# A two-layer decoder on eight cores: the second layer's weights loaded right behind the first loads, two casts moved from VectorE to ScalarE, a small row loaded ahead of a large weight

## The chip, the cores and the metric

One Trainium2 chip, eight cores. Each core computes one of eight independent sequences with a program of its own; nothing passes between cores. The time is the device time in microseconds (us) of the slowest core, as the median of several executions.

## The reference

A decoder of two layers on a sequence of 100 positions and 256 channels, for eight sequences, with a context of 361 positions for each. All numbers are float32. Cut to what matters:

```
x = norm(x + attention0(x))            # channel attention over q, k, v of the normed x; adds x itself
x = norm(x + cross0(x, ctx))           # 16 heads, window of 65 keys, rotary positions, biases
x = norm(x + experts(x))               # the third norm is the one after cross0 and feeds this
x = norm(x + attention1(x))            # 8 heads, low-rank keys and values, no biases
x = norm(x + gelu(x @ ctx.T) @ ctx)
x = norm(x + r(x) * (relu(k(x))**2 @ W_v))
```

The experts: a router takes a softmax over 8 experts and keeps two for each position; every expert computes `(silu(x @ gate) * (x @ up)) @ down` with 352 hidden channels, weighed by the router; a shared expert of 704 hidden channels is added with a sigmoid gate. The kernel computes all of it densely as ten units of 352 hidden channels (eight experts and two halves of the shared one). In the kernel's numbering norm 0 is the one inside attention0, so that the norm ahead of the experts is number 2, the third.

## The kernel before

Each core keeps its whole sequence in on-chip memory; the positions (100) lie on partitions, or the channels (two chunks of 128) where a product needs them turned. There is no loop over tiles of the sequence. The work is one long order written out by hand for each engine, with semaphores between them: TensorE (PE) does products and transposes, ScalarE (ACT) and VectorE (DVE) take results out of the matmul banks, GpSimd (POOL) prepares weights, SyncE (SP) issues nearly all loads in one order.

**Start.** TensorE begins with `keep_warm(0, 9)`, nine products on zeros that feed nothing. The input x is normed (norm 0) and transposed (`to_channels(0, X[1])`) into xT. The products for q and k (`QK0`) accumulate on a bank that `row_added` started with the bias row `row_qk`: a product of `first_row` (one row of ones, the rest zero) with the row, which therefore must be zero elsewhere; VectorE clears it first (`cleared`), and SyncE waits for the clearing before it loads the row.

**Units.** Each unit's weights are one tile of 128 partitions: 1408 columns of gate and up weights (part "gu", 704 KB) and 768 columns of down weights (part "dn", 384 KB). A product in float32 of full accuracy is made from parts: `u_hi` is the weight cast to fp32r, `u_lo` the raw weight less `u_hi`, and each product is three products in fp32r (`tripled`). The cast is `split_hi` (one instruction, ScalarE or, for ("gu", 3) and ("dn", 0), VectorE); the difference is `split_lo` on VectorE or two halves on GpSimd, in the orders `ACT_HI`, `DVE_LO` and `POOL_LO`. There are six slots for ten units. `FIRST_LOADS` fills them; `RELOADED` loads units 6 to 9 into slots that came free: a "gu" part waits for `up_ps` (the up product of the unit six before), a "dn" part for `down_done`.

**Order of TensorE in the units.** In iteration u: `gate_up(u)` (12 products), `hidden_to_channels(u - 1)` (3 transposes, L555), `down(u - 2)` (9 products). `gate_up(u)` waits until both parts are split. On ScalarE iteration u is `silu(u)`, `hidden_hi(u - 1)`, then the casts of `ACT_HI[u]`; on VectorE `weighed(u)` (hid, L1070), `hidden_lo(u - 1)`, then `DVE_LO[u]`.

**Around the third norm.** ScalarE copies y2 (L830) and then the turned x2T_hi; VectorE takes statistics of y2 (L913) and x2T_lo. TensorE needs x2T_hi and x2T_lo for the router's logits and for all units. The two casts on VectorE stand between the last context of cross0 (`context_of(1)`) and the statistics. ScalarE then loads the table for silu (L843).

**Second layer's loads.** wkd, wq, wku and wvu (832 KB together) and wo (512 KB) lie in memory that qkv_w, xk_w, k1p and k1t of the first layers held before; they may be loaded once `v0_ps`, `k1_ps` and `k1_ready` are reached. SyncE issues the first four behind the reload ("gu", 9) and wo with the other inputs of the second layer (parts of cT and cN, wr, wk, wv) behind ("dn", 8). The reload ("dn", 9) is the last one.

Of the kernel before, what the change touches and what calls it, by code (L numbers as in the profile page):

```python
# [22 lines left out]
S, D = 100, 256  # L23
SK = 361
P = 128
KC = D // P
# [11 lines left out]
SLOTS = 6  # L38
# [3 lines left out]
FC = -(-SK // P)  # L42
FROWS = [min(P, SK - f * P) for f in range(FC)]
# [27 lines left out]
               ("dn", 4), ("dn", 5)]  # L71
RELOADED = [("gu", 6), ("gu", 7), ("gu", 8), ("dn", 6), ("gu", 9), ("dn", 7), ("dn", 8), ("dn", 9)]
HALVED = ("gu", 2)
L1_AFTER, L1_OUT_AFTER = ("gu", 9), ("dn", 8)

def lo_pieces(part, u):
# [19 lines left out]
def build(nc, I_, out):  # L97
    ctx = ExitStack()
    with ctx:
# [16 lines left out]
        with ExitStack() as early:  # L116
            qkv_w = sb("qkv_w", [P, KC, 3 * D], F32, early)
# [3 lines left out]
        wq = sb("wq", [P, KC, H1 * D1])  # L121
        wkd = sb("wkd", [P, KC, R1])
        wku = sb("wku", [R1, H1 * D1])
        wvu = sb("wvu", [R1, H1 * D1])
        wo = sb("wo", [P, QC, D])
# [5 lines left out]
        cT = sb("cT", [P, KC, SK])  # L131
        cN = sb("cN", [P, FC, D])
# [135 lines left out]
        def use(u):  # L268
            return u // SLOTS + 1
# [29 lines left out]
        @block.sync  # L299
        def _(sp):  # L300
            def load(dst, name, done):
                sp.dma_start(dst, I_[name]).then_inc(done, 16)

            def load_part(part, u):
                cols = COLUMNS[part]
                sp.dma_start(u_raw[u % SLOTS][:, cols], I_["units"][u, :, cols]).then_inc(ld_u[part, u % SLOTS], 16)

            load(X[0][0:S], "x", ld_x)
            sp.dma_start(qkv_w[:, 1, 0:2 * D], I_["qk_w"][:, 1]).then_inc(ld_q, 16)
            sp.wait_ge(cleared, 1)  # L310
            load(row_qk[0:1], "bias_qk", ld_bqk)
            sp.wait_ge(cleared, 2)
            load(row_all[0:1], "bias_all", ld_b)
            load(qkv_w[:, :, 2 * D:3 * D], "v_w", ld_v)
            sp.dma_start(cT[:, :, 0:S], I_["cT"][:, :, 0:S]).then_inc(ld_k, 16)
            load(xk_w[:], "xk_w", ld_k)
            load(proj_w[:], "proj_w", ld_pw)
            load(rope[:], "rope", ld_rope)
            sp.wait_ge(cleared, 3)
            load(rows[0:1], "rows", ld_rows)  # L320
            sp.dma_start(xq_w[:, :, 0:D], I_["xq_w"][:, :, 0:D]).then_inc(ld_xq, 16)
            load(xv_w[:], "xv_w", ld_xv)
            load(xo_w[:], "xo_w", ld_o)
            load(identb[:], "identb", ld_mask)
            load(maskb[0:S], "maskb", ld_mask)
            load(gate_w[:], "gate_w", ld_mask)
            for part, u in FIRST_LOADS:
                load_part(part, u)
            for part, u in RELOADED:

                if part == "gu":
                    sp.wait_ge(up_ps, u - SLOTS + 1)
                else:
                    sp.wait_ge(down_done, u - SLOTS + 1)
                load_part(part, u)
                if (part, u) == L1_AFTER:
                    sp.wait_ge(v0_ps, KC)
                    sp.wait_ge(k1_ps, KC)
                    sp.wait_ge(k1_ready, KC)
                    load(wkd[:], "wkd", ld_l1)  # L340
                    load(wq[:], "wq", ld_l1)
                    load(wku[:], "wku", ld_l1)
                    load(wvu[:], "wvu", ld_l1)
                if (part, u) == L1_OUT_AFTER:
                    load(wo[:], "wo", ld_wo)
                    sp.dma_start(cT[:, :, S:SK], I_["cT"][:, :, S:SK]).then_inc(ld_f, 16)
                    whole = FC - 1
                    sp.dma_start(cN[:, 0:whole], I_["cN"][0:whole * P].rearrange("(f p) d -> p f d", p=P)).then_inc(ld_f, 16)
                    sp.dma_start(cN[0:FROWS[-1], whole], I_["cN"][whole * P:SK]).then_inc(ld_f, 16)
                    load(wr[:], "wr", ld_r)  # L350
                    load(wk[:], "wk", ld_r)
                    load(wv[:], "wv", ld_r)
            sp.wait_ge(ln_out, NORMS)
            sp.dma_start(out, X[NORMS][0:S]).then_inc(stored, 16)
            sp.wait_ge(stored, 16)
# [4 lines left out]
        def _(pe):  # L360
# [12 lines left out]
            def to_channels(n, src, ready=None, value=0):  # L373
                pe.wait_ge(ready or ln_out, value or n + 1)
                for k in range(KC):
                    T(XT[n][k][:, 0:S], src[0:S, chunk(k)], ident[0:S, 0:S]).then_inc(xT_ps, 1)  # L376
# [4 lines left out]
            def row_added(dst, row, start):  # L381
                mm(dst, first_row[:], row, start=start, stop=False)  # L382
# [17 lines left out]
            def keep_warm(stage, count):  # L400
                for _ in range(count):
                    mm(IDLE[stage][:], warm[:].broadcast_to([P, P]), warm[:].broadcast_to([P, 512]), start=True, stop=True)  # L402

            pe.wait_ge(filled, SET_WARM)
            keep_warm(0, 9)
            pe.wait_ge(ld_c, 16)
            to_channels(0, X[1])
            pe.wait_ge(filled, SET_ONES)
            pe.wait_ge(ld_bqk, 16)  # L410
            for i in range(2):
                row_added(QK0[i][0:S, 0:D], row_qk[:, i * D:(i + 1) * D], True)
            pe.wait_ge(twice_ready, 1)
            mm(Y1[0:S, 0:D], twice[0:S], X[0][0:S], start=True, stop=False)
            pe.wait_ge(ld_q, LD_Q)
# [316 lines left out]
        def _(act):  # L732
# [13 lines left out]
            def half_split_hi(part, u, k):  # L746
                act.wait_ge(ld_u[part, u % SLOTS], 16 * use(u))
                width = (COLUMNS[part].stop - COLUMNS[part].start) // 2
                cols = slice(COLUMNS[part].start + k * width, COLUMNS[part].start + (k + 1) * width)
                A(u_hi[u % SLOTS][:, cols], u_raw[u % SLOTS][:, cols], ACT.Copy).then_inc(u_split[part, u % SLOTS], 1)  # L750
# [62 lines left out]
            def turned_copied(bank, u, ps, done):  # L813
                act.wait_ge(ps, u + 1)
                A(eT[0:S, u], group(bank[0:S, 0:QH * S]), ACT.Copy).then_inc(done, 1)
# [4 lines left out]
            exponentials(S1[2], 2, 2, s1_exp)  # L820
            exponentials(S1[3], 3, 3, s1_exp)
            half_split_hi("gu", 2, 0)
            turned_copied(E1T[3], 3, e1T_ps, e1T_act)
            for c in range(KC):
                act.wait_ge(c1T_ps, c + 1)
# [7 lines left out]
            for k in range(KC):  # L833
# [7 lines left out]
            A(gexp[:, 0:E], ROUTER[0:S, 0:E], ACT.Exp, bias=gmax[0:S, 1:2], scale=rstd[0:S, 2:3],  # L841
              accum_out=gsum[0:S]).then_inc(g_exp, 1)
            nc.scalar.preload_act_table_set("silu_and_others")  # L843

            def silu(u):
                act.wait_ge(gate_ps, u + 1)
# [62 lines left out]
        def _(dve):  # L909
# [24 lines left out]
                dve.wait_ge(ln_rs, n + 1)  # L934
                V.tensor_scalar_mul(X[n + 1][0:S], less_mean[0:S], rstd[0:S, n:n + 1]).then_inc(ln_out, 1)

            def split_hi(part, u):
                dve.wait_ge(ld_u[part, u % SLOTS], 16 * use(u))
                cols = COLUMNS[part]
                V.tensor_copy(u_hi[u % SLOTS][:, cols], u_raw[u % SLOTS][:, cols]).then_inc(u_split[part, u % SLOTS], 1)  # L940

            def chunk_copied(n, k):
                dve.wait_ge(xT_ps, KC * n + k + 1)
                V.tensor_copy(xT[:, k], XT[n][k][:, 0:S]).then_inc(xT_dve, 1)
# [81 lines left out]
                turned_copied(E1T[u], u, e1T_ps, e1T_dve)  # L1026
            context_of(0)
            context_of(1)
            split_hi("gu", 3)
            split_hi("dn", 0)  # L1030
            dve.wait_ge(y2_copied, 1)
            statistics(2)
            for k in range(KC):
# [202 lines left out]
```

## Time and profile before

| | |
|---|---|
| median of 3 runs | 106.36 us (105.26 to 107.17) |
| profiled execution | 106.1 us |
| its span, slowest core (core 2) | 104.3 us |
| spans of the eight cores | 99.7 to 104.3 us |
| TensorE busy | 90.6 us (87%) |
| VectorE, ScalarE, GpSimd busy | 59.1, 59.8, 41.1 us |
| data moved by DMA, one core | 16.74 MB |

### The profile page before, as it was taken

How to read it: one execution, taken by the hardware profiler on the slowest of the kernel's cores; microseconds unless marked ns; L12 is line 12 of the kernel's file. 1: busy time of each engine (PE TensorE's matmuls, PEld its weight loads, DVE VectorE, ACT ScalarE, POOL GpSimd, SP SyncE). 2: the span in 40 equal slices, each digit the busy share in tenths (PEclk: the TensorE clock that was granted, in tenths of full speed). 3: DMA queues.
4: the chain of work that ended last, by engine and by line, in shares of the span. 5: the costliest groups of instructions: out<-in, count | busy, mean ns of one | idle time of the engine just before them, and what ended most of it. 6: DMA issues, size and time to landing. Idle time of an engine off the chain costs nothing.

```text
span 104.3 us, 1610 instructions; the slowest of 8 cores (99.7 to 104.3 us)
## 1 busy us (share of the span) xinstructions
PE 90.6 (87%) x573; PEld 74.0 (71%) x573; DVE 59.1 (57%) x130; ACT 59.8 (57%) x131; POOL 41.1 (39%) x43
## 2 busy tenths in 40 slices
PE   6889999999983999999999999749799999995910
PEld 2266977859932999999999999639398476671800
DVE  5411534486498647598779998061232741646551
ACT  3311766979523795997988651264422721678660
POOL 2100099999998989664999000000000000000000
PEclk9999999999997559999999999995899999999999
DMA  2989999999997108879999996000000000000001
GB/s 64 169 261 308 279 280 317 311 345 327 315 307 248 48 0 272 255 203 349 268 251 252 358 315 243 29 0 0 0 0 6 0 0 0 0 0 0 0 0 39
DMA packets 7166, 16.74 MB, mean 161 GB/s; under 512 B 1248, under 2 KB 3061, under 8 KB 7160
## 3 DMA queue, kind: packets, MB, share of 16 engines
q1 hardware_dynamic: 6872, 16.32, 50.7%
q10 hardware_dynamic: 288, 0.34, 1.7%
q8 instruction: 4, 0.07, 0.2%
q14 instruction: 2, 0.02, 0.0%
HBM read 16.55 MB, written 0.10 MB: 160 GB/s over the span
## 4 chain that ended last, share of the span: by engine, by line
PE 71%; DVE 13%; issue 5%; DMA 4%; ACT 3%; SPq 1%; DVEq 0%
PE bank L366 49%; DMA row_qk<-in_bias_qk 4%; DVE u_hi L940 3%; PE bank L479 3%; PE bank L555 2%; PE bank L484 2%; DVE stats L913 2%; PE bank L379 2%; PE bank L382 2%; PE bank L641 2%; PE bank L657 1%; PE bank L667 1%; PE bank L376 1%; ACT e L810 1%; DVE x L922 1%
## 5 line engine op out<-in xcount | busy, mean ns | idle before, releaser
L724 POOL TENSOR_TENSOR u_lo<-u_raw,u_hi 128x704 fp32r<-128x704 f32 (+1 forms) x17 | 31.3, 1864 | 4.2 <-ACT u_hi L744 3.6
L744 ACT ACTIVATE u_hi<-u_raw 128x768 fp32r<-128x768 f32 (+1 forms) x17 | 17.9, 1091 | 5.3 <-DMA u_raw<-in_units 5.3
L1013 DVE TENSOR_TENSOR u_lo<-u_raw,u_hi 128x768 fp32r<-128x768 f32 (+1 forms) x11 | 15.2, 1397 | 0.0
L366 PE MATMUL bank<-u_hi,x2T_hi 128*100 128x352 f32 x40 | 14.2, 356 | 0.0
L366 PE MATMUL bank<-u_hi,x2T_lo 128*100 128x352 f32 x40 | 14.0, 349 | 0.0
L366 PE MATMUL bank<-u_lo,x2T_hi 128*100 128x352 f32 x40 | 13.9, 349 | 0.0
L402 PE MATMUL bank<-warm 128*128 128x512 bf16 x33 | 10.9, 450 | 0.9 <-POOL epsb L684 0.9
L1070 DVE SCALAR_TENSOR_TENSOR hid<-bank,wtm,sg 100x352 f32<-100x352 f32 x10 | 5.8, 579 | 8.2 <-issue 5.0
L366 PE MATMUL bank<-u_hi,hidT_hi 128*100 128x256 f32 x30 | 9.7, 322 | 0.0
L366 PE MATMUL bank<-u_hi,hidT_lo 128*100 128x256 f32 x30 | 9.1, 304 | 0.0
L366 PE MATMUL bank<-u_lo,hidT_hi 128*100 128x256 f32 x30 | 9.0, 301 | 0.0
L366 PEld LDWEIGHTS bank<-u_hi,x2T_hi 128*100 128x100 f32 x40 | 7.4, 185 | 0.1
L366 PEld LDWEIGHTS bank<-u_lo,x2T_hi 128*100 128x100 f32 x40 | 7.4, 184 | 0.1
L366 PEld LDWEIGHTS bank<-u_hi,x2T_lo 128*100 128x100 f32 x40 | 7.3, 182 | 0.1
L402 PEld LDWEIGHTS bank<-warm 128*128 128x128 bf16 x33 | 3.5, 115 | 5.0 <-issue 2.3
L855 ACT ACTIVATE hidT_hi<-bank 128x300 fp32r<-128x300 f32 x10 | 4.2, 420 | 3.8 <-PE bank L555 3.7
L849 ACT ACTIVATE sg<-bank,rstd 100x352 f32<-100x352 f32 x10 | 5.5, 548 | 1.4 <-PE bank L366 1.4
L555 PE MATMUL bank<-consts,hid 100*128 100x100 f32 x30 | 4.3, 250 | 2.2 <-DVE hid L1070 2.2
L737 ACT ACTIVATE lnv<-mv,epsb 100x1 f32<-100x1 f32 x7 | 2.1, 294 | 7.2 <-DVE mv L918 7.2
L810 ACT ACTIVATE e<-bank,maxs 100x100 f32<-100x100 f32 x20 | 5.0, 355 | 1.6 <-DVE maxs L989 1.6
L366 PEld LDWEIGHTS bank<-u_hi,hidT_lo 128*100 128x100 f32 x30 | 5.5, 183 | 0.0
L366 PEld LDWEIGHTS bank<-u_hi,hidT_hi 128*100 128x100 f32 x30 | 5.4, 181 | 0.1
(209 smaller groups left out, 179.3 us busy)
## 6 DMA issues: line engine op xcount, KB each, us to landing
u_raw<-in_units SPq DMA_DIRECT2D x10, 704.0 KB, 8.8
u_raw<-in_units SPq DMA_DIRECT2D x10, 384.0 KB, 13.6
wq<-in_wq SPq DMA_DIRECT2D x1, 512.0 KB, 7.3
wo<-in_wo SPq DMA_DIRECT2D x1, 512.0 KB, 11.3
cT<-in_cT SPq DMA_DIRECT2D x1, 261.0 KB, 8.6
qkv_w<-in_qk_w ACTq DMA_DIRECT2D x1, 256.0 KB, 4.5
qkv_w<-in_qk_w SPq DMA_DIRECT2D x1, 256.0 KB, 5.2
qkv_w<-in_v_w SPq DMA_DIRECT2D x1, 256.0 KB, 5.4
```

The source lines that it names most:

```text
L366: done = mm(dst, a, b, start=start and n == 0, stop=stop and n == len(pairs) - 1)
L402: mm(IDLE[stage][:], warm[:].broadcast_to([P, P]), warm[:].broadcast_to([P, 512]), start=True, stop=True)
L479: mm(bank, q1r[:, c], k1blk[:, u], start=False, stop=True).then_inc(s1_ps, 1)
L555: t = T(HIDT[u % 2][:, c * S:(c + 1) * S], hid[0:S, u % 2, chunk(c)], ident[0:S, 0:S])
L724: G.tensor_tensor(u_lo[slot][:, piece], u_raw[slot][:, piece], u_hi[slot][:, piece].bitcast(F32), ALU.subtract).then_inc(u_split[part, u % ...
L744: A(u_hi[u % SLOTS][:, cols], u_raw[u % SLOTS][:, cols], ACT.Copy).then_inc(u_split[part, u % SLOTS], 1)
L810: a = A(e[0:S, u, h], bank[0:S, h * S:(h + 1) * S], ACT.Exp, bias=maxs[0:S, row, h:h + 1])
L849: A(sg[0:S, u % 2], GATE[u % 2][0:S, 0:I], ACT.Silu, scale=rstd[0:S, 2:3]).then_inc(silu_ready, 1)
L855: A(hidT[0][:, u % 2], group(HIDT[u % 2][:, 0:IC * S]), ACT.Copy).then_inc(hidT_hi, 1)
L940: V.tensor_copy(u_hi[u % SLOTS][:, cols], u_raw[u % SLOTS][:, cols]).then_inc(u_split[part, u % SLOTS], 1)
L1013: V.tensor_tensor(u_lo[slot][:, cols], u_raw[slot][:, cols], u_hi[slot][:, cols].bitcast(F32), ALU.subtract).then_inc(u_split[part, u % SL ...
L1070: V.scalar_tensor_tensor(out=hid[0:S, u % 2, 0:I], in0=UP[u % 2][0:S, 0:I], scalar=wtm[0:S, w:w + 1], in1=sg[0:S, u % 2], op0=ALU.mult, op ...
```

## The change

1. SyncE issues the 256 KB load of the second half of `qk_w` behind the load of `row_qk`, not ahead of it.
2. TensorE's start: five warm products instead of nine, then the two row products as soon as the row is there, one warm product, and then the transposes of x. Before, the transposes came ahead of the row products.
3. The loads of wkd, wq, wku, wvu and wo are issued right behind `FIRST_LOADS`, ahead of all reloads. cT, cN, wr, wk and wv are issued behind the last reload ("dn", 9).
4. VectorE's casts of ("gu", 3) and ("dn", 0) go to ScalarE: ("dn", 0) behind the first half of ("gu", 2), ahead of the copy of E1T[3]; ("gu", 3) behind the table load for silu, ahead of silu of unit 0.

```diff
@@ sync
             load(X[0][0:S], "x", ld_x)
-            sp.dma_start(qkv_w[:, 1, 0:2 * D], I_["qk_w"][:, 1]).then_inc(ld_q, 16)
             sp.wait_ge(cleared, 1)
             load(row_qk[0:1], "bias_qk", ld_bqk)
+            sp.dma_start(qkv_w[:, 1, 0:2 * D], I_["qk_w"][:, 1]).then_inc(ld_q, 16)
...
             for part, u in FIRST_LOADS:
                 load_part(part, u)
+            sp.wait_ge(v0_ps, KC)
+            sp.wait_ge(k1_ps, KC)
+            sp.wait_ge(k1_ready, KC)
+            load(wkd[:], "wkd", ld_l1)
+            load(wq[:], "wq", ld_l1)
+            load(wku[:], "wku", ld_l1)
+            load(wvu[:], "wvu", ld_l1)
+            load(wo[:], "wo", ld_wo)
             for part, u in RELOADED:
...
                 load_part(part, u)
-                if (part, u) == L1_AFTER:
...
-                if (part, u) == L1_OUT_AFTER:
...
+            sp.dma_start(cT[:, :, S:SK], I_["cT"][:, :, S:SK]).then_inc(ld_f, 16)
...
+            load(wv[:], "wv", ld_r)
@@ tensor
             pe.wait_ge(filled, SET_WARM)
-            keep_warm(0, 9)
-            pe.wait_ge(ld_c, 16)
-            to_channels(0, X[1])
+            keep_warm(0, 5)
             pe.wait_ge(filled, SET_ONES)
             pe.wait_ge(ld_bqk, 16)
             for i in range(2):
                 row_added(QK0[i][0:S, 0:D], row_qk[:, i * D:(i + 1) * D], True)
+            keep_warm(0, 1)
+            pe.wait_ge(ld_c, 16)
+            to_channels(0, X[1])
@@ scalar
             half_split_hi("gu", 2, 0)
+            split_hi("dn", 0)
             turned_copied(E1T[3], 3, e1T_ps, e1T_act)
...
             nc.scalar.preload_act_table_set("silu_and_others")
+            split_hi("gu", 3)
@@ vector
             context_of(1)
-            split_hi("gu", 3)
-            split_hi("dn", 0)
             dve.wait_ge(y2_copied, 1)
             statistics(2)
```

## Rows read from the trace of the kernel before

**Rows 1.** Spans of the cores and mean granted clock of TensorE

```profile
core 0: 99.7 us, clock 0.986
...
core 2: 104.3 us, clock 0.951
```

**Rows 2.** Windows, core 2: length; busy of PE, PEld, DVE, ACT, POOL; clock; DMA; GB/s

```profile
31.30:33.90 2.60, 0.98 (x8) 0.68 (x6) 2.29 (x6) 0.86 (x4) 2.10 (x2) 0.76 0.71 247
33.90:36.50 2.60, 2.60 (x11) 2.52 (x11) 1.67 (x14) 2.03 (x5) 2.60 (x3) 0.50 0.12 47
```

**Rows 3.** Chain that ended last, core 2: start, length, what

```profile
1.60 4.33 DMA row_qk<-in_bias_qk
...
6.06 1.08 PE bank L382 x4
...
7.57 1.73 PE bank L366 x8
...
29.07 3.65 DVE u_hi L940 x2
...
33.65 6.91 PE bank L366 x26
...
65.73 2.88 issue
...
73.79 0.48 ACT y L868 x2
...
83.19 0.44 PE bank L402 x2
```

**Rows 4.** The same chain on core 0

```profile
33.39 4.26 PE bank L366 x26
...
56.83 2.99 PE bank L366 x21
...
63.08 2.46 issue
65.54 0.59 DVE hid L1070
...
69.17 0.48 ACT y L868 x2
```

**Rows 5.** Units, core 2: casts; landing of dn 0; issue of dn 9; its cast

```profile
L744 ACT ACTIVATE u_hi<-u_raw x17: 833/851/1389, 18.6 to 67.2; 128x768 fp32r<-128x768 f32 x9, 128x1408 fp32r<-128x1408 f32 x8
...
DMA to landing us min/median/max: 12.9/12.9/12.9
...
57.40 0.61 SPq L306 DMA_DIRECT2D u_raw<-in_units  x1
...
67.24 0.84 ACT L744 ACTIVATE u_hi<-u_raw 128x768 fp32r<-128x768 f32 x1 [4.06 <-DMA u_raw<-in_units]
```

**Rows 6.** Timeline of TensorE at the start, core 2

```profile
0.89 4.02 PE L402 MATMUL bank<-warm 128*128 128x512 bf16 x9 [0.89 <-POOL epsb L684]
...
5.22 0.42 PE L376 MATMUL bank<-consts,x 100*128 100x100 f32 x2 [0.31 <-DVE x L922]
```

**Rows 7.** Timeline of ScalarE around the third norm, core 2; idle before it in brackets

```profile
27.07 0.50 ACT L815 ACTIVATE eT<-bank 100x400 f32<-100x400 f32 x1 [0.86 <-PE bank L484]
...
30.49 0.38 ACT L830 ACTIVATE y<-bank 100x256 f32<-100x256 f32 x1 [0.77 <-PE bank L507]
...
35.10 1.28 ACT L843 ACT_TABLE_LOAD   x1
36.39 0.55 ACT L849 ACTIVATE sg<-bank,rstd 100x352 f32<-100x352 f32 x1
```

**Rows 8.** Timeline of GpSimd, core 0

```profile
37.88 18.40 POOL L724 TENSOR_TENSOR u_lo<-u_raw,u_hi 128x704 fp32r<-128x704 f32 x8 [0.17 <-ACT u_hi L744]
```

**Rows 9.** Window at the last wait, core 0; columns as in rows 2

```profile
63.00:66.20 3.20, 1.41 (x14) 1.18 (x12) 0.66 (x2) 1.60 (x3) 0.00 (x0) 1.00 0.02 9
```

**Rows 10.** Timeline of TensorE at the start, core 4

```profile
5.57 0.36 PE L376 MATMUL bank<-consts,x 100*128 100x100 f32 x2 [0.90 <-DVE x L922]
```

More of the change, by code:

```diff
@@ L73 @@
 HALVED = ("gu", 2)
-L1_AFTER, L1_OUT_AFTER = ("gu", 9), ("dn", 8)
 def lo_pieces(part, u):
@@ L335, in _ @@
                 load_part(part, u)
-                if (part, u) == L1_AFTER:
[L337 to L343, printed above, removed]
-                if (part, u) == L1_OUT_AFTER:
[L345 to L352, printed above, removed]
+            sp.dma_start(cT[:, :, S:SK], I_["cT"][:, :, S:SK]).then_inc(ld_f, 16)
+            whole = FC - 1
+            sp.dma_start(cN[:, 0:whole], I_["cN"][0:whole * P].rearrange("(f p) d -> p f d", p=P)).then_inc(ld_f, 16)
+            sp.dma_start(cN[0:FROWS[-1], whole], I_["cN"][whole * P:SK]).then_inc(ld_f, 16)
+            load(wr[:], "wr", ld_r)
+            load(wk[:], "wk", ld_r)
+            load(wv[:], "wv", ld_r)
             sp.wait_ge(ln_out, NORMS)
@@ L935, in norm @@
                 V.tensor_scalar_mul(X[n + 1][0:S], less_mean[0:S], rstd[0:S, n:n + 1]).then_inc(ln_out, 1)
[L937 to L940, printed above, removed]
             def chunk_copied(n, k):
```

## Prediction, made before the changed kernel was run

> **What bounds the kernel now.** I read the spans of the cores first, then the chain that ended last on the slowest core, and then the timelines of single engines where the chain leaves TensorE. The time is that of the slowest of eight cores, and the cores differ by 4.6 us though their work is the same [rows 1]. The windows say why: core 2 ran at half of TensorE's clock (1.2 instead of 2.4 GHz) behind the third norm [rows 2], and core 0 did not. The same 26 instructions took 6.91 us on core 2 and 4.26 on core 0 [rows 3, 4]: 2.65 us for the clock alone. From the end of the long wait near the end of the experts to the first copy of y3, core 2 needs 5.18 us and core 0 3.63 [rows 3, 4]: another 1.55. So two kinds of time are to be had: the waits in the chain, and the half-clock stretches that come after waits. The chain has three places where TensorE is not what ends the wait: the row load at the start (4.33 us), two casts on VectorE (3.65 us), and an "issue" piece of 2.88 us at 65.73 [rows 3]. The last isn't issue. ScalarE sat 4.06 us until a DMA of the units landed, and cast it at 67.24 [rows 5]; silu of the last unit stands behind that cast in ScalarE's order, and VectorE's product and TensorE's transposes behind silu.
>
> **Small row first.** SyncE waits for the clearing of row_qk before the row's load in both versions; only the 256 KB load moves behind it. The row was issued at 1.60 and landed 4.33 us later, at 5.92 [rows 3], with 356 KB ahead of it (x and the SyncE half of qk_w, beside what ScalarE had issued). Now it stands behind x's 100 KB alone and goes out up to 0.2 us earlier. Had nothing changed in its way it would land at 5.7; by the bytes ahead it would take 4.33 x 100/356 = 1.2 us and land at 2.6. I take 3.7, an estimate nearer to the low end, since most of what was ahead is gone. The Trainium skill ("DMA: Bandwidth & Descriptors", Queues, rings and completion order) says that each DMA engine takes descriptors of a ring in their order; by that rule alone the row lands right behind x, whose norm must be through before the transposes at 5.22, and so no later than about 4. On TensorE the row products (1.08 us [rows 3]) and one warm product go ahead of the transposes, which start at 5.22 and so have room for them [rows 6]. But nine warm products took 4.02 us, 0.45 each, against 0.22 for each of two in the later chain [rows 3, 6]: the clock was still at its lower level, and there the row products cost up to twice 1.08, and a warm one 0.45. From 3.7 that ends at 5.6 to 6.3 (low clock), so the transposes lose 0.4 to 1.1, and the 1.08 + 0.43 us between them and the product at 7.57 shrink to the wait for the copies of xT, about 0.5, with the x products in it. The SyncE half of qk_w is issued about 0.5 us later and may bind at 6.7 to 6.9. Product at 6.7 to 7.3: I take 0.6 us, with ends -0.5 and 1.0. The low end is the clock: four warm products fewer leave TensorE idle from about 3.1 until the row. The skill ("TensorE: Matmul & The Clock Gate", What's actually happening) says that the default state is throttled and activity releases it; it speaks against this edit. If the rise comes later, row products, transposes and half of the first products run at 1.2 GHz, and the stage gives nothing or loses 0.5.
>
> **Casts before the third norm.** y2 is copied at 30.87 [rows 7], but its statistics start behind the casts, at 32.72 (29.07 + 3.65) [rows 3]. Without them they start at 30.9, 1.8 us earlier; the products with x2T_lo then wait for the ones with x2T_hi, which leaves 1.6. The casts go to ScalarE. That of dn 0 (768 wide, 0.85) stands ahead of the copy of E1T[3], before which ScalarE was idle for 0.86 [rows 5, 7]: nothing, if the data is there; the load was issued at 10.4 and took 12.9 us [rows 5], so it lands at 23.3, nearly 3 us before. Without that cover it would cost up to 0.85. That of gu 3 (1408 wide, 1.39 [rows 5]) stands behind the table load and ahead of silu of unit 0, and this one is on the path. On core 0, which has no half clock to hide it, the chain piece that began at 33.39 begins at 31.8. The table load starts 1.45 behind that on core 2 (35.10 against 33.65 [rows 3, 7]): 33.25, plus 1.28, plus 1.39, plus silu 0.55, plus VectorE's 0.59 [rows 4, 7] gives 37.06 for the first transposes of hidden values, instead of 37.65 (33.39 + 4.26 [rows 4]). Of 1.6 us only 0.6 are left, and TensorE waits about 1 us for unit 0. GpSimd gets gu 3 later too: its eight last pieces on core 0 ran without a pause from 37.88 to 56.3 [rows 8] and would now end near 57.4, while unit 8's products begin about 1.07 into the piece at 56.83 [rows 4], at 57.9, now 57.3. That binds by 0 to 0.3 us; I count 0 in the sum and 0.3 in the range.
>
> **Loads of the second layer.** wkd, wq, wku, wvu and wo are 1344 KB. They go behind the first loads, whose data ends near 34, where the DMA share falls to 0.12 [rows 2]. SyncE's three waits there are for v0, k1 and k1_ready, results of the first and second attention that are long there when unit 0 is multiplied; queued behind them stand only the reloads, whose first wait is for unit 0's up product. At the 247 GB/s just before [rows 2] they end at 39.6, at 300 (an estimate of a full queue) at 38.6. The first reload went out halfway through the 6.91 us at 33.65 [rows 3], near 37.5, and now near 34 to 36; behind the new loads its data starts at 38.6 to 39.6, so it lands 1 to 2 us later than it would without them and within 2 us of where it did. What this frees is the end. The load of dn 9 was issued at 57.40, behind the wo and layer-two inputs, and landed at 67.2 [rows 5]. It now has only reloads ahead: it goes out when unit 3's down product ends, four units of about 3.2 us ahead of 65.73, near 53, and less the gains before it; with only dn 8 and dn 7 before it in the queue it lands at 56 to 60. ScalarE was free for it at 63.2 (67.24 - 4.06) and is now near 61. The wait goes entirely. On core 0 TensorE was busy for 1.41 of the 3.20 us there [rows 9]; those 1.8 and 0.3 of slow restart make 2.1. Next late is TensorE itself, through y3. The six loads of layer two that stay behind (1.1 MB of cT and cN parts and weights) come after dn 9 and are wanted only in the last two sublayers.
>
> **Sum.** Core 0: 99.7 - 0.6 - 0.6 - 2.1 = 96.4. The slowest core has x later: core 4 starts its transposes at 5.57 against 5.22 on core 2 [rows 6, 10], and core 0 is a little ahead of core 2; I take 0.5, which gives 96.9. A half-clock stretch on one core of eight is likelier than none. The wait behind the norm, 1.6 us in a stage where TensorE was busy for 0.98 of 2.60 [rows 2], is gone, but 1 us of idle comes back before the first transposes. A stretch costs core 2 half of 2.65 (its stage was all half clock), 1.3, or 1.55 at the other place; part of it would lie in the wait for unit 0, so I take 1.1: 98.0. The profiled execution took 106.1 with a span of 104.3, so 1.8 outside; its time is 0.3 below the median of 106.36. 98.0 + 1.8 + 0.3 = 100.1 us.
>
> **Rivals.** (1) Chance 0.30: no core keeps a stretch at half clock; then 96.9 + 2.1 = 99.0. For it: the idle before the norm product is what separates the stages; core 0 got through even with it. Against: eight cores must all pass, and the new 1 us of idle.
> (2) Chance 0.20: the slowest core keeps two stretches, or the start loses its clock as well and GpSimd binds: 100.1 + 1.3 to 1.1 + 0.6 + 0.3, so 101.5 to 103. For it: fewer warm products and the skill's rule above.
> (3) Chance 0.05: the change doesn't do what it says at the end, because the reloads, now behind the 1344 KB, are themselves late; the wait of dn 9 stays at half: 1.0 of 2.1 lost and a stretch with it, 103.
> (4) Chance 0.04, slower: ScalarE's in-order cast of gu 6 waits for its reload behind the layer-two loads. It is wanted two units of about 3 us [rows 4] behind the first silu, which comes at 35.9: near 42. To eat the 6.3 us of the sum it must land at 48.3; with 1344 + 704 KB to move after 34, that needs a rate below 150 GB/s. The stage beside it ran at 247 [rows 2], which speaks against it. At 140 GB/s it gives 107, and half clock behind the wait makes 109.
> The forecast itself has 0.41.
>
> **Range and chances.** 98.7 to 103.0: the low end is rival 1 with 0.3 more from the start; the high end takes in rivals 2 and 3. Two per cent, 2.1 us, is about what can be told from no change: 104.2 and 108.5. Faster 0.92, within 0.05, slower 0.03.
>
> **What the profile after would show.** Start: the row's products before the transposes, and the product of q and k starting before 7.1; a later rise of the clock shows as row products that take 0.4 us a piece, not 0.27. Norm: statistics right behind the copy of y2, ScalarE's cast of gu 3 between the table load and the first silu, and a TensorE wait of about 1 us before the first transposes of hidden values. End of the experts: no DMA ahead of ScalarE's last cast, no "issue" piece in the chain. Cores within 2 us of each other. The forecast is wrong if gu 6 or gu 7 is waited for from DMA, if GpSimd's last pieces end the wait of unit 8 by more than 0.3, or if several cores still show two half-clock stretches.

## The result, and the profile after

The changed kernel takes 102.57 us (median of 4 runs, 102.48 to 102.76) beside 106.35 us: ratio 0.968, 95% interval 0.961 to 0.975. The profiled execution took 102.62 us. The forecast was 100.1 us with a range of 98.7 to 103.0, so the direction and the range held and the value was 2.5 us too low. In some executions of every kernel the cores of one die show a lower clock and the time is some per cent longer; the intervals leave such executions out, the start alone and the loads alone had too few others for an interval, and the profiles of the start alone and of gu 3 in halves were taken from such executions.

Spans and mean granted clock, to be read beside [rows 1]:

```profile
core 0: 99.1 us, clock 0.986
...
core 2: 100.8 us, clock 0.989
```

The cores lie between 98.9 and 100.8 us, where they lay up to 4.6 us apart, and core 2's clock rose from 0.951 to 0.989. The chain that ended last on core 2 (start, length, what) answers to [rows 3] and [rows 4]:

```profile
1.42 3.49 DMA row_qk<-in_bias_qk
...
5.05 2.00 PE bank L378 x4
...
8.66 2.47 PE bank L362 x8
...
33.64 0.68 PE bank L362 x6
...
35.26 1.28 ACT L841
...
36.56 1.39 ACT u_hi L741
...
38.01 12.90 POOL u_lo L721 x6
...
50.96 2.18 PE bank L362 x12
...
66.29 0.26 PE bank L552 x3
...
69.16 1.07 PE bank L362 x9
...
70.25 0.48 ACT y L867 x2
```

Three things are to be seen. The casts on VectorE and the "issue" piece of 2.88 us are gone: from unit 8's hidden transposes at 66.29 there is only TensorE up to y3. The row's products take 2.00 us, not 1.08. And a piece stands there that was in no chain before: 12.90 us of GpSimd, six instructions that make the low parts of the units. The timeline of TensorE on core 2 shows these places from its side (start, busy, what, in brackets the idle time before and what ended it); the first two rows answer to [rows 6]:

```profile
0.89 2.32 PE L398 MATMUL bank<-warm 128*128 128x512 bf16 x5 [0.89 <-POOL epsb L681]
5.05 2.00 PE L378 MATMUL bank<-row_qk,first_row 128*100 128x256 f32 x4 [1.84 <-DMA row_qk<-in_bias_qk]
...
39.16 0.48 PE L552 MATMUL bank<-consts,hid 100*128 100x100 f32 x3 [0.92 <-DVE hid L1062]
...
50.96 0.41 PE L362 MATMUL bank<-u_hi,x2T_hi 128*100 128x352 f32 x1 [1.00 <-POOL u_lo L721]
```

GpSimd on core 2, to be read beside [rows 8]; the first row is the last part of a longer run of pieces, from a window that begins at 30 us:

```profile
28.59 6.84 POOL L721 TENSOR_TENSOR u_lo<-u_raw,u_hi 128x704 fp32r<-128x704 f32 x4
...
38.01 21.71 POOL L721 TENSOR_TENSOR u_lo<-u_raw,u_hi 128x704 fp32r<-128x704 f32 x10 [2.59 <-ACT u_hi L741]
```

It stood idle for 2.59 us for ScalarE's cast of gu 3 and then had ten pieces in a row; TensorE waited for the sixth, gu 5's second half.

On core 0, which was early at the start, another engine waits. These are two rows of its chain, and ScalarE's row from its timeline:

```profile
34.04 9.96 DMA u_raw<-in_units
...
44.13 1.18 issue
```

```profile
44.02 2.11 ACT L741 ACTIVATE u_hi<-u_raw 128x1408 fp32r<-128x1408 f32 x2 [2.43 <-DMA u_raw<-in_units]
```

ScalarE's cast of gu 6 waited 2.43 us for the reload, as on cores 4 and 6 (2.3 and 1.8). The queue of SyncE on core 2 (issue, time in issuing) shows what stood ahead of that reload:

```profile
19.08 0.88 SPq L301 DMA_DIRECT2D wkd<-in_wkd  x1
...
25.05 1.17 SPq L301 DMA_DIRECT2D wo<-in_wo  x1
36.34 18.48 SPq L305 DMA_DIRECT2D u_raw<-in_units  x8
54.86 0.58 SPq L342 DMA_DIRECT2D cT<-in_cT  x1
```

The second layer's loads went out from 19.08, not near 34: their waits were met by then, and the queues had no pause yet. The first reload went out at 36.34 on core 2 (34.04 on core 0), within the 34 to 36 of the forecast but for 0.3 us. The same stretch of core 2 as in [rows 2], now one window (length; busy of PE, PEld, DVE, ACT, POOL; clock; DMA; GB/s):

```profile
31.30:36.50 5.20, 4.54 (x28) 3.48 (x28) 2.61 (x17) 3.33 (x10) 4.05 (x3) 1.00 1.01 315
```

The clock is 1.00 where it was 0.76 and 0.50, and the DMA share 1.01 where it was 0.71 and 0.12: the pause is filled.

### The profile page after: what moved, and what is told of

It is laid out like the page before. It is cut to its first block, busy times and chain, and to the rows that moved or that the text cites. A ratio compares the mean times of both kernels' runs of the same rounds, so it can differ in the third digit from the quotient of the medians.

```text
span 100.8 us, 1604 instructions; the slowest of 8 cores (98.9 to 100.8 us)
## 1 busy us (share of the span) xinstructions
PE 87.6 (87%) x570; PEld 70.6 (70%) x570; DVE 56.8 (56%) x128; ACT 61.5 (61%) x133; POOL 43.3 (43%) x43
## 4 chain that ended last, share of the span: by engine, by line
PE 62%; POOL 13%; DVE 8%; ACT 8%; DMA 3%; issue 2%; DVEq 0%; ACTq 0%
PE bank L362 36%; POOL u_lo L721 13%; DMA row_qk<-in_bias_qk 3%; PE bank L378 3%; PE bank L476 3%; PE bank L481 2%; PE bank L372 2%; DVE stats L912 2%; PE bank L638 2%; PE bank L375 2%; PE bank L552 2%; PE bank L654 1%; ACT u_hi L741 1%; ACT L841 1%; PE bank L504 1%
## 5 line engine op out<-in xcount | busy, mean ns | idle before, releaser
L721 POOL TENSOR_TENSOR u_lo<-u_raw,u_hi 128x704 fp32r<-128x704 f32 (+1 forms) x17 | 33.4, 1996 | 2.7 <-ACT u_hi L741 2.6
L741 ACT ACTIVATE u_hi<-u_raw 128x768 fp32r<-128x768 f32 (+1 forms) x19 | 20.2, 1100 | 0.0
L1007 DVE TENSOR_TENSOR u_lo<-u_raw,u_hi 128x768 fp32r<-128x768 f32 (+1 forms) x11 | 17.1, 1572 | 0.0
L362 PE MATMUL bank<-u_hi,x2T_hi 128*100 128x352 f32 x40 | 13.2, 330 | 1.0 <-POOL u_lo L721 1.0
L362 PE MATMUL bank<-u_hi,x2T_lo 128*100 128x352 f32 x40 | 12.9, 323 | 0.0
L362 PE MATMUL bank<-u_lo,x2T_hi 128*100 128x352 f32 x40 | 12.9, 323 | 0.0
L398 PE MATMUL bank<-warm 128*128 128x512 bf16 x30 | 9.8, 431 | 0.9 <-POOL epsb L681 0.9
L362 PEld LDWEIGHTS bank<-u_hi,x2T_hi 128*100 128x100 f32 x40 | 6.6, 164 | 1.2 <-POOL u_lo L721 1.2
L362 PEld LDWEIGHTS bank<-u_lo,x2T_hi 128*100 128x100 f32 x40 | 6.6, 165 | 0.0
L695 POOL TENSOR_TENSOR k1t<-k1p,rope 128x100 f32<-128x100 f32 x2 | 0.8, 396 | 10.8 <-ACT k1p L768 10.8
```

What stands on the lines that cost most here:

```text
L362: done = mm(dst, a, b, start=start and n == 0, stop=stop and n == len(pairs) - 1)
L721: G.tensor_tensor(u_lo[slot][:, piece], u_raw[slot][:, piece], u_hi[slot][:, piece].bitcast(F32), ALU.subtract).then_inc(u_split[part, u % ...
L1007: V.tensor_tensor(u_lo[slot][:, cols], u_raw[slot][:, cols], u_hi[slot][:, cols].bitcast(F32), ALU.subtract).then_inc(u_split[part, u % SL ...
```

## The experiments

All times are medians; "before" is the kernel before on the same chip in the same call. The start of a core is told by VectorE's copy of k, the first work behind the q and k products: at 7.9 to 8.7 on all cores before, at 7.1 to 10.3 after (9.4, 10.3 and 9.9 on cores 1, 2 and 7). A core above 9 is called late. The changed kernel did not run again beside the experiments: where one of them is compared with its 102.57 us, or two of different groups with each other, the comparison goes from one group of runs to another, and in these the kernel before has medians from 106.06 to 106.88 us. Differences of less than about 1 us between such medians are not taken as shown.

### The parts alone

**The start alone.** 

> The kernel before with the new start alone (row load ahead of the 256 KB load, row products ahead of the transposes, five and one warm products instead of nine). Theory: on the cores where the row lands late (core 2: 4.92 in the changed kernel) TensorE has idled behind five warm products, the row products and the transposes run at the lower clock (row products x4 near 2.0 us instead of 1.08), and the first copy of k comes 1 to 2 us later; on cores where it lands early it comes 1 us sooner. The time is the slowest core's: 0 to 1.5 us slower than the kernel before, ratio 1.000 to 1.014. Rival (the prediction's term): the start gains 0.6 us on every core, ratio 0.994.

```
+ load(row_qk[0:1], "bias_qk", ld_bqk)   # ahead of the 256 KB load
- keep_warm(0, 9); transposes; row products
+ keep_warm(0, 5); row products; keep_warm(0, 1); transposes
```

106.56 us (104.63 to 107.96) beside 106.88: no gain can be told by the medians, and with four runs that lie 3.3 us apart no loss either. Four cores were late (9.13, 9.20, 9.94, 10.21), and the row's products took 2.00 us on all eight. On core 5:

```profile
5.42 2.00 PE L382 MATMUL bank<-row_qk,first_row 128*100 128x256 f32 x4 [2.21 <-DMA row_qk<-in_bias_qk]
```

**The casts alone.** 

> The kernel before with the casts of dn 0 and gu 3 moved to ScalarE alone. Theory: the statistics of the third norm start 1.6 to 1.8 us sooner, TensorE waits about 1 us for hidden unit 0, the half-clock stretch behind the norm goes on the slowest core (up to 2.65 us there), and the wait for dn 9's load stays and takes back whatever arrives there early, since that load's time is set by the queue: 1.0 to 2.5 us faster, ratio 0.976 to 0.990. Rival A (the prediction's terms without the load): 0.6 us by the norm and nothing of the clock, ratio 0.994. Rival B: the dn 9 load follows the units, so that it moves with them and nothing is taken back: 3 us, ratio 0.972.

```
- split_hi("gu", 3); split_hi("dn", 0)     # VectorE
  half_split_hi("gu", 2, 0)                    # ScalarE
+ split_hi("dn", 0)
  preload_act_table_set("silu_and_others")     # ScalarE
+ split_hi("gu", 3)
```

103.38 beside 106.88, ratio 0.969 (0.960 to 0.979): 3.5 us, over the 1.0 to 2.5 expected and nearer to rival B. The statistics came at 30.4 to 30.6 on four cores, the first hidden transposes 6.4 us later on every core, the granted clock from 30 to 95 us was 1.00 on all eight, and TensorE waited 1.0 us for GpSimd at unit 5 on all eight. ScalarE's wait for dn 9 did not stay as I had expected: 0 to 2.4 us instead of 3.5 to 4.3. The queue of SyncE on core 2 says why; [rows 5] has dn 9 issued at 57.40:

```profile
34.03 9.40 SPq L306 DMA_DIRECT2D u_raw<-in_units  x5
...
52.17 0.33 SPq L306 DMA_DIRECT2D u_raw<-in_units  x1
```

The first reload waits for unit 0's up product. Before, that ran late and at half clock on core 2, as the same queue of the kernel before shows:

```profile
37.85 8.72 SPq L306 DMA_DIRECT2D u_raw<-in_units  x5
```

Now the first reload goes at 34.03, and everything queued behind it follows, dn 9 by 5.2 us.

**The loads alone.** 

> The kernel before with the second layer's loads alone moved ahead of the reloads. Theory: the wait for dn 9 (2.1 us) goes, with the half clock behind it on the cores that had one (1.55 us on core 2), and the stretch behind the third norm stays: 2.1 to 3.6 us faster, ratio 0.966 to 0.980. Rival: the reload of gu 6, behind 1344 KB, is waited for by ScalarE and takes 1 to 2 us of it: ratio 0.985 to 0.99.

```
+ wkd, wq, wku, wvu, wo issued behind the first loads
- the same loads behind gu 9 and dn 8; cT, cN, wr, wk, wv behind dn 8
+ cT, cN, wr, wk, wv behind dn 9
```

102.65 beside 106.88, two of the four runs at 101.7 and 101.8: by the median 4.2 us, over the 2.1 to 3.6 expected. No core waits for dn 9 and none for GpSimd; gu 6 is waited for by 1.2 us at most. So by the medians this part alone does as much as the whole change, and the two large parts don't add: 3.5 and 4.2 us alone, and together 4.0 (next run) or, with the new start, 3.8. The half-clock stretch behind the norm is still there, on all eight cores: statistics to first hidden transposes 6.6 to 8.0 us, where core 0 needed 5.1 before, with a mean granted clock of 0.66 to 0.83 from 30 to 40 us. Core 0's chain:

```profile
28.65 3.65 DVE u_hi L936 x2
33.22 7.17 PE bank L362 x26
```

**The change without its start.** 

> The changed kernel with the old start (casts and loads as changed). Theory: the slowest cores of the changed kernel (2 and 7) copy k 1.5 to 1.8 us sooner, so that it is 1.0 to 1.5 us faster than the changed kernel, near 101.3 us, ratio to the kernel before near 0.953. Rival A (the prediction's term): it loses 0.6 us, near 103.2. Rival B: what the start gives comes back as a wait for gu 6's reload, which is bound by the queues and not by TensorE: no difference from the changed kernel, 102.3 to 102.8.

102.85 us (102.77 to 103.25), ratio 0.967 (0.961 to 0.974): not 101.3, and not to be told from the changed kernel. Two cores were late here with the old start (10.81 and 10.06). My theory that the new order alone makes late cores fell with this run: both orders have them, and in most profiles that have a late core the slowest of the eight is one. Rival B is borne out on the six others: ScalarE waits 1.0 to 2.2 us for gu 6 there, and TensorE then 0.5 to 1.4 us for VectorE's low part of it.

### What makes a core late, and what is lost in the units

**Eight warm products.** 

> The changed kernel with eight warm products ahead of the row instead of five. Theory: what makes a core late at the start is TensorE idle between the last warm product and the row's landing; three more of 0.45 us cover 1.35 us of it, so that the row products of nearly all cores take 1.1 us instead of 2.0 and k is copied below 8.6 on them, where the changed kernel had 9.4 to 10.3 on three cores: 0.5 to 1.5 us faster than the changed kernel, 101.1 to 102.1. Rival: cores are late at the start whatever TensorE does (the old start had three late cores in the kernel with the casts alone and two with casts and loads, at 9.9 to 10.9), so as many cores stay above 9.8 and the time is that of the changed kernel, 102.3 to 102.8.

```
- keep_warm(0, 5)
+ keep_warm(0, 8)
```

103.17 us (101.94 to 105.51), ratio 0.965 (0.945 to 0.985). No core was late (7.5 to 8.83), as the theory said, but the time did not fall: ScalarE now waits for gu 6 on all eight, 1.3 us at the least and 3.91 us on core 4, which ended last:

```profile
46.28 2.11 ACT L741 ACTIVATE u_hi<-u_raw 128x1408 fp32r<-128x1408 f32 x2 [3.91 <-DMA u_raw<-in_units]
```

**Second layer's loads behind dn 9.** 

> The changed kernel with wkd, wq, wku, wvu and wo issued behind dn 9 instead of in the pause. Theory: on cores that start early the wait for gu 6's reload (1.8 to 2.4 us in the changed kernel) goes, and dn 9 stays early, since no other load stands ahead of it either way; the slowest cores, which GpSimd binds, keep their time: 0 to 0.3 us from the changed kernel, 102.3 to 102.8, with spans of the early cores 0 to 1 us shorter. Rival A: the pause was needed, the second layer's loads come too late for its products and cost over 1 us. Rival B: gu 6's wait comes from the reload itself (6 us from issue to landing) and stays.

```
- wkd, wq, wku, wvu, wo
  for part, u in RELOADED: ...
+ wkd, wq, wku, wvu, wo
  cT, cN, wr, wk, wv
```

103.2 us, ratio 0.969 (0.958 to 0.979). No core waits for any load of the units, neither gu 6 nor dn 9, and from y3 to the end core 0 needs 30.5 us as before. So the placing ahead of the reloads was not needed: the wait for dn 9 is gone with the loads ahead of all reloads and behind them all, and was there when they stood among them. All eight cores wait 1.0 us for GpSimd, and six were late at the start. The latter would fit the 0.6 us above the changed kernel, which is too little to be shown.

**gu 5 to VectorE, gu 6 to GpSimd.** 

> The changed kernel with gu 5's low parts made by VectorE and gu 6's by GpSimd. Theory: GpSimd's six pieces ahead of unit 5 took 12.90 us and TensorE waited 1.2 us for the last two; with them on VectorE unit 4 follows unit 3 by 3.25 instead of 4.5 us on the cores that GpSimd binds, and GpSimd has gu 6 done before unit 6 wants it: 0.7 to 1.2 us faster than the changed kernel, 101.4 to 101.9. Rival A: VectorE's turn comes later than GpSimd's and the same wait stands one unit on. Rival B: GpSimd is one behind for good, so that the 1.2 us come back at unit 6 or 8: no difference, 102.3 to 102.8.

```
- POOL_LO: ... ("gu", 5), ("gu", 7), ("gu", 8)     VectorE: ("gu", 6)
+ POOL_LO: ... ("gu", 6), ("gu", 7), ("gu", 8)     VectorE: ("gu", 5)
```

103.81 us, ratio 0.977 (0.959 to 0.994): not the 0.7 to 1.2 us faster than the changed kernel that I expected, and by its median 1.2 us slower, though the interval holds that kernel's 0.968. On five cores TensorE waits 1.4 us for VectorE at the same unit 5; on the other three it waits 1.5 us for GpSimd three units on. Cores 4 and 2:

```profile
49.73 0.41 PE L362 MATMUL bank<-u_hi,x2T_hi 128*100 128x352 f32 x1 [1.43 <-DVE u_lo L1007]
```

```profile
61.79 0.41 PE L362 MATMUL bank<-u_hi,x2T_hi 128*100 128x352 f32 x1 [1.47 <-POOL u_lo L721]
```

Rival A came true on the five (though not a unit later), rival B on the three. Giving the piece to the other engine moves the wait. That GpSimd's late begin is the cause is what the next run tests.

**gu 3 in halves.** 

> The changed kernel with gu 3's cast in two halves, the first ahead of the copy of y2, the second behind the table load. Theory: GpSimd can begin the low part of gu 3 some 2.5 us sooner, has gu 5 done before TensorE wants it, and silu of unit 0 follows the table load 0.9 us sooner, so that TensorE's wait of 1 us for unit 0 is mostly gone too; the copy of y2 is late by up to 0.5 us if the half cast stands in its way: 1.2 to 2.0 us faster than the changed kernel, 100.6 to 101.4. Rival: with the idle ahead of unit 0 and of unit 5 gone, ScalarE's wait for gu 6's reload, bound by the queues, takes what is won on every core: 102.3.

```
  copy of ctx1T[1]
+ half_split_hi("gu", 3, 0)
  copy of y2
  ...
  preload_act_table_set("silu_and_others")
- split_hi("gu", 3)
+ half_split_hi("gu", 3, 1)
```

102.41 us (101.82 to 104.11), ratio 0.960 (0.944 to 0.976): by its median not the 1.2 to 2.0 us expected. GpSimd is waited for on no core, and TensorE's wait for unit 0 fell from 0.92 to 0.34 us (core 0: span 97.2). The rival came true: ScalarE waited for gu 6 on all eight cores, 0.4 us at the least. Core 2, early with its k at 7.39, waited 4.99 us and ended at 101.3. This profile is of the longest execution, 104.11 us, so the size of that wait may not be typical; eight warm products had shown 3.91.

```profile
45.38 2.11 ACT L741 ACTIVATE u_hi<-u_raw 128x1408 fp32r<-128x1408 f32 x2 [4.99 <-DMA u_raw<-in_units]
```

### Taken together

**Loads, and warm products in the wait behind the norm.** 

> The kernel before with the second layer's loads moved (as in the run of the loads alone) and six warm products put into TensorE's wait of 1.36 us behind the third norm; casts and start as before. Theory: the half-clock stretch behind the norm comes from that wait, so no core has one; the first hidden transposes come 5.1 us behind the statistics on every core (as on core 0 of the kernel before) instead of 6.6 to 8.0, and the units run at 3.25 us with no wait for GpSimd, since gu 3 is cast early: 1 to 2 us faster than the loads alone (101.7 to 102.6), 99.8 to 101.3, and faster than the changed kernel without its casts. Rival A: the stretch does not come from the wait, and cores keep it: 101.7 to 102.6. Rival B: gu 6's reload, bound by the queues, takes what is won: ScalarE waits 1 to 2 us on most cores, 101.5 to 102.5.

```
  ROUTER products with x2T_hi
+ keep_warm(2, 6)
  pe.wait_ge(x2_lo, KC)
```

102.19 us, ratio 0.961 (0.953 to 0.969). The half clock is gone on all eight cores: from statistics to the first hidden transposes each needs 5.10 to 5.12 us, with the same casts on VectorE and a granted clock of 1.00 from 30 to 95 us. Core 1's chain, beside core 0 of the loads alone above:

```profile
34.41 1.34 PE bank L398 x6
...
35.76 4.28 PE bank L362 x26
```

The six products are the only difference from the loads alone, so idle TensorE is what costs the clock there. The time gained little (102.19 beside 102.65, across groups). The profile shows what else was there: three late cores (10.3 to 10.6), and 3.0 us of waiting for gu 6 on cores 0 and 7.

**Three edits on top of the change.** 

> The changed kernel with three edits together: eight warm products ahead of the row, gu 3 cast in halves, the second layer's loads behind dn 9. Theory: each takes a wait that the others leave (late cores at the start; GpSimd ahead of unit 5 and TensorE ahead of unit 0; ScalarE for gu 6's reload), so every core is like core 0 of the run with the halves, 97.2 us, less 0.5 for that core's waits, and the slowest 1 us behind it for its later x: 99.3 to 100.3. Rival A: the second layer's loads, once behind dn 9, make a wait there: 101. Rival B: one core in eight still starts late: 101 to 101.5.

99.75 us (99.09 to 101.54, 6 runs), ratio 0.937 (0.929 to 0.944). Three of the cores, the fastest and the slowest among them:

```profile
core 1: 96.0 us, clock 0.984
...
core 3: 97.2 us, clock 0.989
...
core 5: 97.6 us, clock 0.993
```

No late core (k at 7.4 to 8.95), no wait of TensorE for GpSimd, 3.25 us from unit to unit on every core. Core 5 is the last because of a load of the start, the 256 KB that were moved behind the row:

```profile
4.13 1.03 PE L378 MATMUL bank<-row_qk,first_row 128*100 128x256 f32 x4
...
7.81 1.97 PE L362 MATMUL bank<-qkv_w,xT 128*100 128x256 f32 x8 [1.82 <-DMA qkv_w<-in_qk_w]
```

**The same with the old casts and warm products.** 

> As the run before this one, but with the old casts on VectorE and six warm products in the wait behind the third norm instead of gu 3 in halves on ScalarE. Theory: full clock through the norm and no wait for GpSimd, 0.6 us behind the run with the halves for the statistics that start 1.6 us later: 99.8 to 100.9. Rival: the cores fall to half clock anyway, 101.5 to 102.5.

99.91 us (99.6 to 101.38), ratio 0.940 (0.934 to 0.946): not to be told from the run before. Moving the casts off VectorE and filling the wait they cause give about the same. This run also shows that the casts' 3.65 us ([rows 3]) are not the price of the casts as such. On cores 0 and 2 the same two took 1.35 us together (0.88 and 0.55), on the six others 3.73 (1.79 and 2.02), at these times on cores 0 and 1:

```profile
29.47 1.35 DVE L938 CAST u_hi<-u_raw 128x1408 fp32r<-128x1408 f32 x2
```

```profile
28.59 3.73 DVE L938 CAST u_hi<-u_raw 128x1408 fp32r<-128x1408 f32 x2
```

GpSimd makes low parts beside them in both cases: on core 0 its piece under the casts took 3.0 us, on core 1 2.2. So where the casts are short GpSimd's piece is long, and the reverse. Which of the two waits for the other was not varied.

**The same with the old start.** 

> The changed kernel with gu 3 cast in halves and the second layer's loads behind dn 9, but with the old start (256 KB load ahead of the row, nine warm products, transposes ahead of the row products). Theory: the old start has late cores too (two in the profile of the changed kernel with it, three in that of the casts alone), 2 us behind the others, and now nothing else covers it: 1 to 1.5 us slower than the same kernel with the new order and eight warm products, 100.8 to 101.3, with one or two cores of eight at 98.5 to 99.5 and the rest at 96 to 97.5. Rival: with nine warm products the old start is as even as the new one, and the two kernels have the same time, 99.5 to 100.2.

101.0 us, ratio 0.953 (0.942 to 0.963), by the medians 1.25 us behind the new order with eight warm products (0.929 to 0.944), as expected. The two intervals still touch. Seven cores lie between 96.2 and 97.5, and core 5 at 99.1:

```profile
0.89 4.02 PE L398 MATMUL bank<-warm 128*128 128x512 bf16 x9 [0.89 <-POOL epsb L680]
5.63 0.56 PE L372 MATMUL bank<-consts,x 100*128 100x100 f32 x2 [0.72 <-DVE x L922]
6.49 2.00 PE L378 MATMUL bank<-row_qk,first_row 128*100 128x256 f32 x4 [0.30 <-DMA row_qk<-in_bias_qk]
```

Counted over the profiles, the new order with five warm products had 13 late cores of 24 (the changed kernel, loads behind dn 9, the swap; 19 of 40 with the start alone and the halves), the old start 9 of 48 (before, casts, loads, no new start, loads with warm products, this one), and the new order with eight warm products none of 24.

## Why the prediction was right in direction and 2.5 us too low

The steps are compared on the base of its sum, core 0 before, with core 2 after. Times are those at which work starts, from the timelines of single engines; the last column is the forecast's.

| to | core 0 before | core 2 after | this stretch | forecast |
|---|---|---|---|---|
| copy of k | 8.18 | 10.31 | +2.13 | -0.1 (-0.6 and x late 0.5) |
| statistics, third norm | 32.39 | 32.74 | -1.78 | -1.6 |
| first hidden transposes | 37.49 | 39.16 | +1.32 | +1.0 |
| unit 8's hidden transposes | 62.91 | 66.13 | +1.55 | 0 |
| copy of y3 | 69.17 | 70.25 | -2.14 | -2.1 |
| a half-clock stretch | | | 0 | +1.1 |
| copy of y3 to the end | | | 0.0 | 0 |
| end, the whole span | 99.7 | 100.8 | +1.1 | -1.7 |

**Casts: right.** Of 1.8 us at the statistics 0.5 are left at the first hidden transposes, for the 0.6 of the sum; TensorE waits 0.92 us for unit 0. What the prediction did not ask is why two casts took 3.65 us on VectorE. With the 1.35 of two cores above they would have been over before y2 was copied (29.07 + 1.35 = 30.42 on core 2 before, y2 at 30.87).

**Loads, end: right in size, wrong in cause.** The wait for dn 9 went, 2.14 for 2.1. But the pause at 34 had no part in it: the loads went out near 19, and placing them behind dn 9 takes the wait away as well. What I called rival 4, ScalarE waiting for gu 6, did come, at 1.8 to 2.4 us on three early cores instead of the 6.3 that I asked of it to turn the sign. I had treated it as all or nothing; it is a term that grows as the other terms shrink: 3.9 us with eight warm products. By the prediction's own signs of being wrong ("if gu 6 or gu 7 is waited for from DMA") this step failed.

**Start: the failed step of the first half.** The sum had 0.6 us of gain with ends -0.5 and 1.0; core 2 lost 1.8 against its own 8.47 at the copy of k. Two things were off. The row landed at 4.92 on core 2, an advance of 1.0 where I took 2.2, and TensorE had idled 1.84 us for it. By the rule of the Trainium skill that I cited ("DMA: Bandwidth & Descriptors", Queues, rings and completion order) it would have landed by about 4; six cores agree with that (their row products start at 3.58 to 4.03), cores 1 and 2 do not (4.62 and 5.05). And I bounded the lower clock's cost at 0.5, one short stage, while row products, transposes, product and half of the first q and k products ran at 1.2 GHz: 2.00 against 1.08, and 2.47 against 1.73 for q and k. Late cores were 13 of 24 with five warm products and none of 24 with eight. The Trainium skill ("TensorE: Matmul & The Clock Gate", What's actually happening) has it that the default is throttled and that activity releases it; the runs agree. I cited that rule and still gave it to a rival and not to the sum. One bound of that step was also off by its own rows: from a row at 3.7 the row products and a warm one end at 5.0 at the higher clock (1.08 + 0.22), not at 5.6.

**GpSimd: the failed step of the second half.** I took its last eight pieces from core 0 before, shifted them by the 1.1 us of a later first cast, and looked at the last of them, unit 8: 0 to 0.3. The run of pieces is longer, not only later. Before, gu 3's two pieces were done in the time of the norm; now they stand at its head, so gu 5 is ready after six pieces, 12.90 us behind 38.01, at 50.91. TensorE wanted it at 49.96. Unit 5 binds by 1.0 us (1.25 from unit to unit), and unit 8 by 0.15 more. The halves confirm it: they start GpSimd earlier, and its wait is gone on eight cores.

**Half clock: right that the norm's wait caused it, wrong that one stretch would stay.** No core fell in the middle of the changed kernel (the granted clock is 1.00 on all eight from 30 to 95 us), though TensorE still waits 0.9 to 1.0 us twice on five of them. I had also counted the stretch on one slow core; statistics to first hidden transposes took 6.5 to 7.8 us on six of eight cores before and 5.1 on cores 0 and 7. Here the error of 1.1 us went the other way and hid a part of the rest: 2.2 of start and 1.55 of units and 0.1 of norm, less 1.1 of clock, give the 2.8 us of span by which I was off (2.5 in the medians). That the time still fell inside the range is in part luck: the term for a stretch that did not come made up for a third of what was missed.

**The sum itself.** It added the parts. Alone they give 3.5 and 4.2 us, together 3.8. Casts at full clock also bring the reloads forward, and with them dn 9, so either part takes most of the same wait away, and what both would give runs into GpSimd or gu 6. Start, GpSimd and gu 6 each hide the others: no single edit of the four that followed brought more than 0.2 us by its median, which is within what the groups differ by, and three together brought 2.8.

Of the cases, rival 2 came nearest (101.5 to 103, where its own terms end at 102.1): the start lost its clock and GpSimd bound, but no stretch was kept.

What stays open: why the row, with the same loads ahead of it, lets its products start anywhere between 3.4 and 5.6 us on different cores and executions of the new order. No run varied what the other cores move at that time. Untried, too, is the rival to the move of the casts: leaving them on VectorE at a place where GpSimd makes no low parts.

## What to carry to other kernels

When a cast or copy moves to a later place, redo the whole list of the engine that consumes its result, and look for the first consumer that finds its piece missing, not at the last. Price a wait of TensorE with the work behind it at half clock, and try filling it with warm products before moving real work around it; in two kernels that differ in this, six of them did about what the move of the casts did. Before work is moved for what it costs, ask what ran beside it: the two casts took 3.65 us in one place and 1.35 in another. When each of several edits alone brings nothing, read in each profile which wait has taken over, and try them together.

## What the runs showed of the hardware

An instruction on VectorE that reads two operands from SBUF and one on GpSimd that does so slow each other. In the run of the loads alone, core 2, VectorE's low part of the same shape took 0.95 us while GpSimd was between two pieces (idle to 42.24) and 2.12 when it began during one, which ended 1.3 us later:

```profile
41.31 0.95 DVE L1009 TENSOR_TENSOR u_lo<-u_raw,u_hi 128x768 fp32r<-128x768 f32 x1
...
44.30 2.12 DVE L1009 TENSOR_TENSOR u_lo<-u_raw,u_hi 128x768 fp32r<-128x768 f32 x1
```

```profile
42.24 3.37 POOL L720 TENSOR_TENSOR u_lo<-u_raw,u_hi 128x704 fp32r<-128x704 f32 x2 [1.12 <-ACT u_hi L740]
48.20 8.93 POOL L720 TENSOR_TENSOR u_lo<-u_raw,u_hi 128x704 fp32r<-128x704 f32 x4 [2.59 <-ACT u_hi L740]
```

GpSimd's own pieces run from 1.7 us (3.37 for two) to a mean of 2.2 (8.93 for four, with VectorE's low parts beside them). The Trainium skill ("SBUF — State Buffer", Who interferes with whom) has the two engines share a read port when VectorE has two inputs in SBUF, and the rows agree. GpSimd's six pieces in the changed kernel took 12.90 us, beside VectorE's low parts, and not 10.3 (six times a quarter of the 6.84 us that four took before them). On core 2 the three of them that began while a VectorE low part was under way took 2.43, 2.43 and 3.07 us, the other three 1.68 to 1.76. It is so on all eight cores: of the ten last pieces, those that began beside one took over 2.4 us, the others under 1.8. No run varied this sharing by itself.

A core that is early can end last: with eight warm products core 4 copied k at 7.93 and waited 3.91 us for gu 6, and its span of 101.4 us was the longest.
